# A seventh layer 0 product in high and low parts in a cross network over embeddings

## The edit

Layer 0 is regrouped. Six tiles now use all 128 rows (117 before), and the 18 products left over fill a seventh tile. This one is stacked: its high parts stand in rows 0 to 17 and again in rows 32 to 49, its low parts in rows 64 to 81, and its weights are split likewise, so one fp32r matmul of 82 rows does what an fp32 matmul did before. ScalarE writes the two high copies, VectorE multiplies the 18 products once per pair of groups and subtracts for the low part. `x_lay` has seven layouts instead of six and takes 22 DMAs a quarter instead of 18. The places in `L0_PLACES` stay as they are.

```diff
-SHIFTS = (F + 1) // 2
 SPK = P // F
 KR = SPK * F
-KT = -(-SHIFTS // SPK)
-NA, NB = 2, 4
-LEFT, RIGHT = [1, 0], [1, 3, 5, 7]
-Z_TILES = [(0, 0), (0, 1), (0, 2), (0, 3), (1, 0), (1, 1), (1, 2)]
-SHORT = 3
-KLAST = (SPK - 1) * F
-ROTATIONS = [[a] * SPK for a in LEFT] + [[b + KT * k for k in range(SPK)] for b in RIGHT]
-WRAP = F + max(max(r) for r in ROTATIONS)
+NA, NB = 2, 3
+KT = NA * NB
+LEFT, RIGHT = [1, 0], [[1, 7, 13], [3, 9, 15], [5, 11, 17]]
+EXTRA = [1, 0, 19, 21, 20]
+ROTATIONS = [[a] * SPK for a in LEFT] + RIGHT
+REST = 18
+REST_LEFT, REST_RIGHT = 4, 22
+LAYS = NA + NB + 2
+RUNS = [[(k * F, r, F, 1) for k, r in enumerate(rotations)] + [(KR, EXTRA[n], P - KR, 2)]
+        for n, rotations in enumerate(ROTATIONS)]
+RUNS += [[(0, REST_LEFT, REST, 2)], [(0, REST_RIGHT, REST, 2)]]
+WRAP = REST_RIGHT + 2 * REST - 1
+HI, HI_AGAIN, LO = 0, 32, 64
+REST_ROWS = LO + REST
 QG = 4
 QUARTERS = GPT // QG
 QC = QG * P
-LAYOUTS = (NA + NB) * SPK
+LAYOUTS = sum(len(runs) for runs in RUNS)
...
+            sp.dma_start(rest_two[:, 0], rest_a).then_inc(s_w0, 16)
+            sp.dma_start(rest_two[:, 1], rest_b).then_inc(s_w0, 16)
...
-                for n, rotations in enumerate(ROTATIONS):
-                    for k, r in enumerate(rotations):
-                        sp.dma_start(x_lay[k * F:(k + 1) * F, q % 2, n, :], cols[r:r + F, :]).then_inc(s_lay[q % 2], 16)
...
+                for n, runs in enumerate(RUNS):
+                    for run in runs:
+                        sp.dma_start(x_lay[run[0]:run[0] + run[2], q % 2, n, :],
+                                     cols[rows_of(run), :]).then_inc(s_lay[q % 2], 16)
...
+            def z_high(t, pair):
+
+                wait(act, s_z, t, GPT, PAIR * pair + PAIR)
+                wait(act, s_cin0, t, PPT, pair)
+                rest = z[0:REST, pair % 2, KT, :]
+                nc.scalar.copy(z_rest[HI:HI + REST, :], rest)
+                nc.scalar.copy(z_rest[HI_AGAIN:HI_AGAIN + REST, :], rest).then_inc(s_zhi, 1)
...
+                        if m == 2 and i % PAIR == 0 and not (last and i + PAIR >= GPT):
+                            z_high(t, i // PAIR + 1)
...
-                for m in (0, 2) if i == 0 else (4,):
+                for m in (0, 2) if i == 0 else (4, 6):
                     act.wait_ge(s_spread, m + 1)
                     first_copy(nc.scalar.copy, m, s_first_act)
+                if i == 0:
+                    act.wait_ge(s_zero, 1)
+                    z_high(0, 0)
...
-                lay = x_lay[0:KR, q % 2, :, cols]
-                to = z[0:KR, i // PAIR % 2, :, i % PAIR * P:(i % PAIR + 1) * P]
-                nc.vector.tensor_tensor(to[:, 0:NB, :], lay[:, 0, :].unsqueeze(1).broadcast_to([KR, NB, P]),
+                lay = x_lay[:, q % 2, :, cols]
+                to = z[:, i // PAIR % 2, :, i % PAIR * P:(i % PAIR + 1) * P]
+                if i % PAIR == PAIR - 1:
+                    both = slice((i % QG - 1) * P, (i % QG + 1) * P)
+                    nc.vector.tensor_tensor(z[0:REST, i // PAIR % 2, KT, :], x_lay[0:REST, q % 2, NA + NB, both],
+                                            x_lay[0:REST, q % 2, NA + NB + 1, both], ALU.mult)
+                nc.vector.tensor_tensor(to[:, 0:NB, :], lay[:, 0, :].unsqueeze(1).broadcast_to([P, NB, P]),
                                         lay[:, NA:NA + NB, :], ALU.mult)
-                nc.vector.tensor_tensor(to[:, NB:KT, :], lay[:, 1, :].unsqueeze(1).broadcast_to([KR, KT - NB, P]),
-                                        lay[:, NA:NA + KT - NB, :], ALU.mult).then_inc(s_z, 1)
+                nc.vector.tensor_tensor(to[:, NB:KT, :], lay[:, 1, :].unsqueeze(1).broadcast_to([P, NB, P]),
+                                        lay[:, NA:NA + NB, :], ALU.mult).then_inc(s_z, 1)
+
+            def z_low(t, pair):
+
+                wait(dve, s_zhi, t, PPT, pair + 1)
+                nc.vector.tensor_tensor(z_rest[LO:LO + REST, :], z[0:REST, pair % 2, KT, :],
+                                        z_rest[HI:HI + REST, :].bitcast(F32), ALU.subtract).then_inc(s_zlo, 1)
...
+                    if i % PAIR == 0 and not (last and i + PAIR >= GPT):
+                        z_low(t, i // PAIR + 1)
...
+            nc.vector.tensor_tensor(rest_sum, rest_two[:, 0], rest_two[:, 1], ALU.add).then_inc(s_rest, 1)
+            dve.wait_ge(s_rest, 1)
+            nc.vector.tensor_copy(w0_rest[:, :], rest_sum).then_inc(s_rest, 1)
+            dve.wait_ge(s_rest, 2)
+            again = slice(HI_AGAIN, HI_AGAIN + REST)
+            nc.vector.tensor_tensor(w0_rest[again, :], rest_sum[again, :], w0_rest[again, :].bitcast(F32),
+                                    ALU.subtract).then_inc(s_w0sum, 1)
...
-                for m in (1,) if i == 0 else (3, 5):
+                for m in (1, 3) if i == 0 else (5,):
                     dve.wait_ge(s_spread, m + 1)
                     first_copy(nc.vector.tensor_copy, m, s_first_dve)
 
-                dve.wait_ge(s_first_act, 2 if i == 0 else 3)
-                dve.wait_ge(s_first_dve, 1 if i == 0 else 3)
+                dve.wait_ge(s_first_act, 2 if i == 0 else 4)
+                dve.wait_ge(s_first_dve, 2 if i == 0 else 3)
                 products(0, i)
                 products(0, i + 1)
                 if i == 0:
+                    z_low(0, 0)
...
-                rows = KLAST if k == SHORT else KR
-                ins = nc.tensor.matmul(cin0, w0[0:rows, k, :], z[0:rows, pair % 2, k, :],
-                                       start=(k == 0), stop=(k == KT - 1))
-                if k == KT - 1:
-                    ins.then_inc(s_cin0, 1)
...
+                if k < KT:
+                    nc.tensor.matmul(cin0, w0[:, k, :], z[:, pair % 2, k, :], start=(k == 0), stop=False)
+                else:
+                    wait(pe, s_zlo, t, PPT, pair + 1)
+                    nc.tensor.matmul(cin0, w0_rest[:, :], z_rest[:, :], start=False, stop=True).then_inc(s_cin0, 1)
```

More of the change, by code:

```diff
@@ L103, in dve_j, with rows_of, dlrm_cin_kernel @@
     return range(JC * (AC + m), min(JC * (AC + m) + JC, F))
+def rows_of(run):
+    at, r, n, step = run
+    return slice(r, r + (n - 1) * step + 1, step)
 def dve_steps(n):
     return n // DC * STEPS + n % DC * JC
-def dlrm_cin_kernel(nc, tables, ids, dense_t, w0a, w0b, b0, w1_t, b1, w2_t, b2,
+def dlrm_cin_kernel(nc, tables, ids, dense_t, w0a, w0b, rest_a, rest_b, b0, w1_t, b1, w2_t, b2,
                     wt1, bt1, wt2, bt2, wt3, identity, spreads, row_mask, turned, out):
@@ L127, in dlrm_cin_kernel @@
         w2 = sb("w2", [P, F, H])
-        w0 = sb("w0", [KR, KT, H])
+        w0 = sb("w0", [P, KT, H])
+        w0_rest = sb("w0_rest", [REST_ROWS, H], F32R)
         wt1_z = sb("wt1_z", [P, 3, N1])
@@ L146, in dlrm_cin_kernel @@
         x_bd = sb("x_bd", [P, GPT, F])
-        x_lay = sb("x_lay", [P, 2, NA + NB, QC])
-        z = sb("z", [P, 2, KT, PAIR * P])
+        x_lay = sb("x_lay", [P, 2, LAYS, QC])
+        z = sb("z", [P, 2, KT + 1, PAIR * P])
+        z_rest = sb("z_rest", [REST_ROWS, PAIR * P], F32R)
         x1_hi = sb("x1_hi", [P, 4 * P], F32R)
@@ L153, in dlrm_cin_kernel @@
         scaled = sb("scaled", [P, SLOTS, JC * H])
-        w0_two = scaled[0:KR, :, :].rearrange("p s n -> p (s n)")[:, 0:2 * KT * H].rearrange(
+        w0_two = scaled[:, :, :].rearrange("p s n -> p (s n)")[:, 0:2 * KT * H].rearrange(
             "p (a k h) -> p a k h", a=2, k=KT)
         spread = scaled[0:WRAP, :, :].rearrange("f s n -> f (s n)")[
-            :, 2 * KT * H:2 * KT * H + (NA + NB) * KR].rearrange("f (n r) -> f n r", n=NA + NB)
+            :, 2 * KT * H:2 * KT * H + LAYS * P].rearrange("f (n r) -> f n r", n=LAYS)
         parts = sb("parts", [P, PARTS, H])
@@ L166, in dlrm_cin_kernel @@
         z_top = sb("z_top", [P, 3, P])
+        rest_two = z_top[0:REST_ROWS, 0:2, :]
+        rest_sum = z_top[0:REST_ROWS, 2, :]
         h1 = sb("h1", [P, N1 // P, P])
@@ L185, in dlrm_cin_kernel @@
         two_banks = [y_dve[2], y_dve[0]]
-        first_banks = [y_dve[2], y_dve[0], y_dve[1], misc, g_ps, y_act[0]]
+        first_banks = [y_dve[2], y_dve[0], y_dve[1], y_act[1], misc, g_ps, y_act[0]]
         s_ids = sem("ids_loaded")
@@ L203, in dlrm_cin_kernel @@
         s_w0sum = sem("w0_summed")
+        s_rest = sem("w0_rest_steps")
         s_bias = sem("biases_made")
@@ L215, in dlrm_cin_kernel @@
         s_lay = [sem("x_laid_out_even"), sem("x_laid_out_odd")]
+        s_zero = sem("z_rest_cleared")
+        s_zhi = sem("z_rest_high_made")
+        s_zlo = sem("z_rest_low_made")
         s_cin0 = sem("cin0_summed")
@@ L244, in dlrm_cin_kernel, with first_parts @@
         block = ctx.enter_context(nc.Block())
+        def first_parts(m):
+            if m == 3:
+                return [(LAYS - 1, 0), (LAYS - 1, 1)]
+            return [(m % 4 * 2 + k, m // 4) for k in range(2)]
         def first_copy(copy, m, written):
[L248 to L251, removed]
+            if m == 3:
```

(68 more changed lines are left out.)

## The computation

```python
e = jnp.stack([tbl_f[ids[:, f]] for f in range(39)], axis=1)      # 1024 x 39 x 16
def _cin_layer(X0, Xi, W, b):                                     # W: 128 x (39 * Fi)
    Wr = W.reshape(H, F0_, Fi)
    return jnp.einsum('hjk,bjd,bkd->bhd', Wr, X0, Xi) + b[None, :, None]
Xi = X0
for W, b in Ws:                                                   # Fi = 39, 128, 128
    Xi = _cin_layer(X0, Xi, W, b)
    res.append(Xi.sum(axis=2))
z = jnp.concatenate(res, axis=1)
h = jnp.concatenate([z, dense_ctx], axis=1)
h = relu(h @ W_top1 + b_top1); h = relu(h @ W_top2 + b_top2); y = h @ W_top3
```

## Where the time went without the edit

| | before |
|---|---|
| time, median of 3 | 1381.44 us |
| profiled execution, its own time | 1379.27 us |
| its span | 1377.5 us |
| TensorE matmul busy | 1299.1 us (94%) |
| VectorE busy | 1147.7 us (83%) |
| GpSimd busy | 1026.8 us (75%) |
| ScalarE busy | 847.8 us (62%) |
| granted TensorE clock, mean | 0.994 |

### Profiler output for the unedited kernel

The page is one execution under the profiler, slowest core; times in us unless marked ns, Lnnn a source line. Parts: engine busy times, 40 slices in busy tenths (PEclk is TensorE's granted clock), DMA queues, the critical chain, the costliest instruction groups (busy, mean ns, idle before and its releaser), DMA issues.

```text
span 1377.5 us, 22775 instructions
## 1 busy us (share of the span) xinstructions
PE 1299.1 (94%) x6256; PEld 1070.9 (78%) x6256; DVE 1147.7 (83%) x2999; ACT 847.8 (62%) x2833; POOL 1026.8 (75%) x850
## 2 busy tenths in 40 slices
PE   0689999999999999999999999999999999999998
PEld 0577777887788777887778878887788877788887
DVE  2269999689986999779996899969997799968984
ACT  1156676566656666566665667656665667656772
POOL 7778888678876788677886788867886778845661
PEclk9899999999999999999999999999999999999999
DMA  6121221112111221113210221111211122101000
GB/s 228 35 64 48 46 73 46 30 31 63 47 47 45 37 63 40 32 45 67 52 47 19 41 64 47 48 44 30 61 40 42 45 57 61 42 13 38 6 2 0
DMA packets 100328, 64.91 MB, mean 47 GB/s; under 512 B 70821, under 2 KB 77069, under 8 KB 99525
## 3 DMA queue, kind: packets, MB, share of 16 engines
q1 hardware_dynamic: 89513, 60.70, 16.6%
q0 software_dynamic: 10688, 2.76, 2.5%
HBM read 14.02 MB, written 2.24 MB: 12 GB/s over the span
## 4 chain that ended last, share of the span: by engine, by line
PE 70%; DVE 14%; POOL 9%; issue 4%; ACT 1%; DMA 0%; POOLq 0%; DVEq 0%; ACTq 0%
PE y_act L744 23%; PE y_dve L744 22%; PE cin L735 12%; DVE parts L612 7%; PE misc L778 5%; POOL parts L381 5%; PE g_ps L768 3%; DVE z L576 3%; POOL emb_first L368 3%; DVE z L574 2%; POOL emb L368 2%; PE misc L789 1%; ACT scaled L445 1%; PE misc L799 1%; DVE z_top L640 1%
## 5 line engine op out<-in xcount | busy, mean ns | idle before, releaser
L445 ACT ACTIVATE scaled<-y_act,x_bd 128x128 f32<-128x128 f32 x2560 | 723.7, 373 | 434.9 <-PE y_act L744 421.6
L612 DVE SCALAR_TENSOR_TENSOR parts<-y_dve,x_bd,parts 128x128 f32<-128x128 f32 x2432 | 663.9, 338 | 152.2 <-PE y_dve L744 138.8
L381 POOL TENSOR_TENSOR parts<-parts,scaled 128x512 f32<-128x512 f32 x384 | 533.6, 1390 | 128.6 <-ACT scaled L445 111.3
L368 POOL DMA_INDIRECT emb<-in_tbl,ids_tile x295 | 290.5, 985 | 51.8 <-POOL parts L381 26.4
L744 PE MATMUL y_act<-w_hi,x_hi 128*128 128x512 f32 x640 | 321.1, 502 | 1.8 <-DVE x_lo L595 1.2
L744 PE MATMUL y_dve<-w_hi,x_hi 128*128 128x512 f32 (+1 forms) x640 | 287.3, 449 | 25.2 <-DVE parts L612 24.1
L735 PE MATMUL cin<-z,w 117*128 117x256 f32 (+1 forms) x896 | 267.5, 381 | 0.0
L381 POOL TENSOR_TENSOR parts<-scaled 128x512 f32<-128x512 f32 x128 | 165.1, 1290 | 129.9 <-ACT scaled L445 52.5
L744 PE MATMUL y_act<-w_hi,x_lo 128*128 128x512 f32 x640 | 252.2, 394 | 0.0
L744 PE MATMUL y_act<-w_lo,x_hi 128*128 128x512 f32 x640 | 250.5, 391 | 0.0
L744 PE MATMUL y_dve<-w_hi,x_lo 128*128 128x512 f32 (+1 forms) x640 | 244.5, 382 | 0.0
(11 more groups left out here) (91 smaller groups left out, 756.9 us busy)
## 6 DMA issues: line engine op xcount, KB each, us to landing
x_lay<-x_f SPq DMA_DIRECT2D x558, 78.0 KB
emb<-in_tbl,ids_tile POOLq DMA_INDIRECT x295
x_diag<-x_bd SPq DMA_DIRECT2D x256, 9.8 KB
g_sb<-in_w_t SPq DMA_DIRECT2D x1, 2496.0 KB, 13.0
w<-in_w_t SPq DMA_DIRECT2D x1, 2496.0 KB, 18.8
turned<-emb SPq DMA_DIRECT2D x7, 312.0 KB, 5.2
x_f<-turned SPq DMA_DIRECT2D x7, 312.0 KB
x_f<-turned SPq DMA_DIRECT2D x7, 128.0 KB
```

What stands on the lines that cost most here:

```text
L368: nc.gpsimd.indirect_dma_start(out=to[:, f * D:(f + 1) * D], out_offset=None, in_=tables[f], in_offset=bass.IndirectOffsetOnAxis(ap=indice ...
L381: nc.gpsimd.tensor_tensor(out_, a, b, ALU.add).then_inc(s_pool, 1)
L445: ins = nc.scalar.activation(to[:, k * H:(k + 1) * H], y_act[(AC * i + m) % ACT_BANKS][:, k * H:(k + 1) * H], ACT.Copy, scale=x_bd[:, i, j ...
L612: nc.vector.scalar_tensor_tensor(out=acc, in0=bank[:, k * H:(k + 1) * H], scalar=x_bd[:, i, j:j + 1], in1=acc, op0=ALU.mult, op1=ALU.add). ...
```

## Forecast, written ahead of the run

TensorE was taken to bound the steady part (70% of the chain). Saving 16 us, less 10 us of VectorE and 2 us of start, left -4 us, put at -4 to -10 us: 1374 us, range 1363 to 1386 us.

## Measured

New time over old: 1.0079, so slower.

| | before | after |
|---|---|---|
| time, median | 1380.99 us | 1392.24 us |
| ratio, 95% interval | | 1.0079 (1.0067 to 1.0092) |
| span of the profiled execution | 1377.5 us | 1388.8 us |
| VectorE busy | 1147.7 us | 1192.3 us |
| GpSimd busy | 1026.8 us | 1056.3 us |

A forecast was written before the change was run, and what follows sets the result against it.

The forecast's parts named there:

- TensorE's saving of 0.315 us a pair of groups, 20 us in all: On TensorE, each pair's seventh product falls from 0.43 to 0.115 us; 20 us if all lay on the path.
- VectorE's added busy time, 50 to 75 us: On VectorE, two new 256-column instructions a pair, less a smaller first product, add 0.8 to 1.2 us a pair.
- The start, 2 us: At the kernel's start, a seventh bank and a pass through high and low parts cost 2 us.
- A fifth of the path lost to VectorE and four fifths of the cut kept: On the chain, 16 of 20 us are kept; where VectorE already ends it, new work adds some 10 us.
- The forecast's way to the slower side: VectorE's new instructions, stretched by GpSimd, make VectorE the limit in every group: 1390 us; chance of slower 0.17.

## Afterwards

### Why the prediction was wrong

*TensorE's saving of 0.315 us a pair of groups, 20 us in all: near.* The fp32r product took 0.12 to 0.13 us on the path, 0.43 us before. With every VectorE product turned into a copy with one input in SBUF, so that none waited for GpSimd, the change made the kernel 15.6 us faster (1353.28 to 1337.65 us).

*VectorE's added busy time, 50 to 75 us: a little less.* It gained 44.6 us (1147.7 to 1192.3). The two new instructions a pair (the product of the 18 remaining rows, and the subtraction for its low part) took 772 and 581 ns on average, 87 us in all, where 500 to 700 ns each were estimated. The two old multiplications lost 39 us (279.2 to 240.1), where 0.1 us a group, 13 us, was estimated.

*The start, 2 us: 0.9 us.* So much later did the first pass over layer 1 begin (75.44 and 76.32 us in the two chains of waits).

*A fifth of the path lost to VectorE and four fifths of the cut kept, because VectorE, busy for about 9.5 us of each 9.85 us, stays under TensorE: this step failed.* VectorE was in fact busy for 887 of the 980 us between 215 and 1195 us, 91%, and never full; still TensorE's share of the chain of waits fell from 70% to 37%, and VectorE and GpSimd together took 52%. The step compared average busy times, and took the stretched lengths of the multiplications (1140 and 1041 ns) as fixed prices. They aren't prices: as copies of the same size with one input in SBUF the same instructions took 673 and 540 ns. The rest is waiting for GpSimd's additions of 1.3 us, and GpSimd waits for VectorE in turn. Nor was GpSimd priced at all, whose additions got longer too, from 1390 to 1468 ns on average. Against the lengths in the two kernels made of such copies (for VectorE 673 and 540 ns before, 534, 534, 397 and 411 ns after; 1293 ns for 384 of GpSimd's additions), the two engines lost 161 us to each other before and 205 us after. VectorE's part went from 124 to 138 us and GpSimd's from 37 to 67 us.

The main cause of the measured outcome is this mutual waiting in a ring, in which the new VectorE instructions count in full. GpSimd begins a group when VectorE's sum of the one before is made, and VectorE begins its sums when GpSimd's additions are done. Once the ring is the limit, whatever lengthens it makes both engines late, PSUM banks come free later for TensorE, and its shorter program only waits longer: its wait for banks at the weight load grew from 49.8 to 82.5 us, which is the saving of 20 us and the loss of 11 us together. Three runs show it from two sides. With the waits taken out (all VectorE products as copies with one input in SBUF) the kernel before took 1353.28 us and the one after 1337.65 us, 27 us and 55 us below their times with the waits, and the change became a gain of 15.6 us. With the waits left nearly as they were and the two new instructions cut from 256 to 8 columns the kernel took 1364.79 us, 15.5 us below the kernel before.

*The forecast's way to the slower side, VectorE's new instructions stretched by GpSimd until VectorE is the limit in every group, at 1390 us:* it came near in time, and the stretching is the right word, but the mechanism is only half of it. VectorE alone wasn't the limit, GpSimd was in the ring with it, and the old multiplications were stretched as well. Nor do the waits go with the new instructions. With both left out the kernel took 1395.11 us, and with both kept but one input of each taken from PSUM, so that they themselves never waited, 1395.68 us. The waits then turned up at the two old multiplications, in the second group of each pair above all: with both left out, 46 of 48 of each were stretched there, against 1 and 7 of 48 before; with the PSUM input 41 of 48 of the second one. In these two kernels GpSimd held 4% and 6% of the chain, so it was not the ring of the kernel after that set their time, but VectorE, stretched, and TensorE. The time follows how the programs of VectorE and GpSimd fall against each other, not only how much work VectorE has. Leaving out ScalarE's two copies (1392.47 us) changed nothing.

The Trainium skill's page "SBUF — State Buffer", section "Who interferes with whom", states the rule: two SBUF inputs on VectorE contend with a GpSimd instruction that reads SBUF, and one such input, outside VectorE's two-port modes, doesn't. The runs agree, with 529 to 552 ns for the one-input form of 384 columns and 537 to 1715 ns for the two-input form.

What stays open is why leaving the two new instructions out moved the waits into the second group of each pair. The split of 512 and 384 columns into twice 384, the earlier chunks of TensorE and the later ones of ScalarE were not tried one by one.

### What to carry to other kernels

When VectorE multiplies SBUF by SBUF while GpSimd adds, read the shortest and longest of each instruction, not its mean: here a mean of 948 ns against a shortest of 537 ns was waiting, and it moved when other instructions were left out. Before cutting the engine that bounds a kernel, see whether two others are tied in a ring close below it, and price the ring's round rather than busy shares. Here taking the conflict out, in kernels that leave out one factor of each product, was worth 27 us to the old kernel and 55 us to the new one, more than the cut itself.

### What the runs showed of the hardware that was not expected

- Which of the two engines waits isn't settled once for a run of instructions. From 622.98 us one GpSimd addition went ahead of each of two VectorE multiplications in a row (1.63 and 1.55 us on the chain, against 0.54 us). At 634.73 us an addition was ready while the rest product ran, and both multiplications behind it still went first (540 and 539 ns, and 2.22 us for the addition). What decides between the two isn't shown.
- A short instruction can wait nearly as long as a large one: the rest product on 8 columns took 147 ns at its shortest, 556 ns in the median and 1175 ns at its longest; on 256 columns 404, 693 and 1545 ns.
- Less work on one engine went with a slower program: with two VectorE instructions a pair left out, 1395.11 us, and with them kept at 8 columns, 1364.79 us.
- A reduction over an axis of length 1 took 529 to 552 ns for 384 columns, about as long as the shortest multiplication of that size (537 ns), and none was stretched.
